# One packed word for two units: fewer register loads, fields taken by shift and mask

**Profile.** The page is one execution under the profiler, slowest core; times in us unless marked ns, Lnnn a source line. Parts: engine busy times, 40 slices in busy tenths (PEclk is TensorE's granted clock), DMA queues, the critical chain, the costliest instruction groups (busy, mean ns, idle before and its releaser), DMA issues.

```text
span 433.6 us, 8234 instructions
## 1 busy us (share of the span) xinstructions
PE 311.9 (72%) x2102; PEld 262.9 (61%) x2102; DVE 237.9 (55%) x1025; ACT 204.7 (47%) x606; POOL 224.7 (52%) x249
## 2 busy tenths in 40 slices
PE   7397797799649622027888888888887888888882
PEld 5175776587436511015777777777777777777771
DVE  4226869888886876962444445444444444433331
ACT  3254567667554300006565555555556556444440
POOL 5601400386678577767730377777777333233331
PEclk9859678978986665556999999999999999999997
DMA  8923003513111111111210012111211000001000
GB/s 215 311 64 97 1 0 99 136 51 89 34 47 42 39 46 53 53 47 53 61 34 2 21 52 60 53 58 55 59 53 56 25 20 26 26 19 33 22 25 18
DMA packets 26705, 24.42 MB, mean 56 GB/s; under 512 B 3987, under 2 KB 23587, under 8 KB 26662
## 3 DMA queue, kind: packets, MB, share of 16 engines
q0 software_dynamic: 6144, 13.32, 9.9%
q1 hardware_dynamic: 20518, 10.58, 9.1%
HBM read 15.14 MB, written 8.75 MB: 55 GB/s over the span
## 4 chain that ended last, share of the span: by engine, by line
PE 38%; issue 19%; POOL 18%; DVE 16%; DVEq 3%; ACT 2%; DMA 2%; POOLq 0%; ACTq 0%
PE at_ps L1240 17%; POOL sorted_rows L340 11%; PE wh_ps L1220 7%; DVE rows L1036 6%; PE at_ps L1238 4%; POOL rstd L349 4%; PE wh_ps L1107 3%; DVEq L1036 2%; DVE rows L610 2%; PE q_ps L1212 1%; DVEq L1017 1%; DVE bn L630 1%; DVE bn L638 1%; ACT wh L421 1%; POOL rows L370 1%
## 5 line engine op out<-in xcount | busy, mean ns | idle before, releaser
L527 ACT ACTIVATE hid<-wh_ps,unit_w 128x128 f32<-128x128 f32 x310 | 97.0, 364 | 103.3 <-PE wh_ps L1220 103.3
L1036 DVE SCALAR_TENSOR_TENSOR rows<-at_ps,rows 128x128 f32 x155 | 54.4, 351 | 126.1 <-PE at_ps L1240 125.4
L376 POOL DMA_INDIRECT out_x<-rows x64 | 62.6, 978 | 91.9 <-DVE rows L1036 82.5
L1240 PE MATMUL at_ps<-experts,hid 128*128 x620 | 105.7, 293 | 0.0
L1220 PE MATMUL wh_ps<-xnT,unit_w 128*128 x620 | 96.3, 279 | 0.5 <-DVE xnT L1029 0.5
L1240 PEld LDWEIGHTS at_ps<-experts,hid 128*128 128x128 f32 x620 | 81.2, 191 | 4.3
L1220 PEld LDWEIGHTS wh_ps<-xnT,unit_w 128*128 128x128 f32 x620 | 82.7, 194 | 1.1 <-issue 0.8
L340 POOL DMA_INDIRECT sorted_rows<-rows,pos x64 | 64.5, 1009 | 33.5 <-issue 17.3
L370 POOL DMA_INDIRECT rows<-sorted_rows,row_of x64 | 61.4, 959 | 20.8 <-issue 17.4
L1238 PE MATMUL at_ps<-experts,ones_bf 65*128 x155 | 35.0, 226 | 39.6 <-DVE rows L1036 37.9
L1238 PEld LDWEIGHTS at_ps<-experts,ones_bf 65*128 65x128 bf16 x155 | 15.2, 98 | 54.1 <-issue 54.1
(11 more groups left out here) (188 smaller groups left out, 407.6 us busy)
## 6 DMA issues: line engine op xcount, KB each, us to landing
xnT<-in_x SPq DMA_DIRECT2D x8, 512.0 KB, 4.6
adj_sb<-in_adj SPq DMA_DIRECT2D x8, 512.0 KB, 5.2
experts<-in_L_ffn_W SPq DMA_DIRECT2D x1, 1024.0 KB, 6.7
experts<-in_L_ffn_W SPq DMA_DIRECT2D x2, 512.0 KB, 8.0
sorted_rows<-rows,pos POOLq DMA_INDIRECT x64, 2.4
rows<-sorted_rows,row_of POOLq DMA_INDIRECT x64, 2.5
out_x<-rows POOLq DMA_INDIRECT x64, 2.2
w_raw<-in_L_gnn_W SPq DMA_DIRECT2D x1, 64.0 KB, 3.2
```

The costliest lines, as they stand in the source:

```text
L376: nc.gpsimd.indirect_dma_start(out=out_v, out_offset=bass.IndirectOffsetOnAxis(ap=rows[:, q + 1, TOK:TOK + 1].bitcast(I32), axis=0), in_=r ...
L527: last = nc.scalar.activation(hid[:, n % HR, c, :], wh_ps[:, n % 3, c * P:(c + 1) * P], ACT.Gelu, bias=unit_w[:, n % WR, B1 + c:B1 + c + 1])
L1036: nc.vector.scalar_tensor_tensor(out=o, in0=at_ps[:, n % 3, 0:P], scalar=rows_flat[:, bass.ds(cw + CW, 1)], in1=o, op0=ALU.mult, op1=ALU.a ...
L1240: last = nc.tensor.matmul(at_ps[:, n % 3, 0:P], hid[:, n % HR, c, :], experts[:, bass.ds(e, 1), W2C + c * P:W2C + (c + 1) * P], start=Fals ...
```

**Starting point.**

| | us |
|---|---|
| median of 3 runs (432.86 to 437.01) | 433.7 |
| the profiled execution, by the clock of the runs | 435.39 |
| its span in the profile | 433.6 |
| TensorE matmuls busy (share of the span) | 311.9 (72%) |
| VectorE busy | 237.9 (55%) |
| ScalarE busy | 204.7 (47%) |
| GpSimd busy | 224.7 (52%) |
| TensorE busy in the 60 us from 300 to 360, at granted clock 1.00 | 49.07 |

**Computes.**

```python
def _L0_gnn_ref(h, adj, W, a):
    Wh = jnp.matmul(h, W)
    s1 = jnp.einsum('bnf,f->bn', Wh, a[:Fout, 0])
    s2 = jnp.einsum('bnf,f->bn', Wh, a[Fout:, 0])
    e = jax.nn.leaky_relu(s1[:, :, None] + s2[:, None, :], negative_slope=ALPHA)
    attn = jax.nn.softmax(jnp.where(adj > 0, e, NEG_INF), axis=2)
    return jnp.matmul(attn, Wh)

def _L0_ffn_ref(x, gate_w, gate_b, W1, b1, W2, b2):
    probs = jax.nn.softmax(xf @ gate_w + gate_b, axis=-1)
    top2_vals, top2_idx = jax.lax.top_k(probs, 2)
    cw = jnp.zeros((N, Ee)).at[jnp.arange(N)[:, None], top2_idx].add(top2_vals)
    def step(acc, params):
        w1, bb1, w2, bb2, we = params
        h = jax.nn.gelu(xf @ w1 + bb1, approximate=False)
        y = h @ w2 + bb2
        return (acc + we[:, None] * y, None)
    ...

x = x + _L0_gnn_ref(_layernorm(x), adj, L0_gnn_W, L0_gnn_a)
x = x + _L0_ffn_ref(_layernorm(x), ...)
```

**Modification.** The table shrinks from three rows of 160 and more numbers to 80 words. A word holds a pair of units: in its lower ten bits expert and tile of the second unit, above them those of the first. TensorE and VectorE each load one word a pair. Each use of an expert or tile number takes its field from the word by shift and mask; VectorE works the offset of the row weights out from tile and expert. Weights are copied six units ahead in place of five, into a ring of eight buffers in place of six.

```diff
-AHEAD = 5
+AHEAD = 6
+WORDS = UP // 2
-WR = 6
+WR = 8
+FIELD = 1024
...
-        table = sb("table", [1, 3, UP + AHEAD], I32)
+        odd_units = sb("odd_units", [1, WORDS])
+        table = sb("table", [1, WORDS], I32)
...
+        def expert_in(word, k):
+            return within((word >> 10 if k == 0 else word) & (E - 1), E - 1)
+
+        def tile_in(word, k):
+            return within(word >> 13 if k == 0 else (word >> 3) & 127, NT)
...
-            nc.vector.tensor_scalar(value_cols[:, E:E + 1], part[:, :], 1.0, None, ALU.add)
+            nc.vector.tensor_scalar(value_cols[:, E:E + 1], part[:, :], float(E), float(E), ALU.mult, ALU.add)
...
-            nc.vector.tensor_copy(table[0:1, 0, 0:UP], wh_ps[0:1, 0, 0:UP])
-            nc.vector.tensor_copy(table[0:1, 1, AHEAD:AHEAD + UP], wh_ps[0:1, 1, 0:UP]).then_inc(table_step, 1)
+            nc.vector.tensor_copy(odd_units[0:1, :], wh_ps[0:1, 0, 1:UP:2]).then_inc(table_step, 1)
             table_wait(31)
-            nc.vector.scalar_tensor_tensor(out=table[0:1, 2, AHEAD:AHEAD + UP], in0=table[0:1, 1, AHEAD:AHEAD + UP],
-                                           scalar=float(ROW), in1=table[0:1, 0, 0:UP], op0=ALU.mult, op1=ALU.add)\
-                .then_inc(table_ready, 1)
+            nc.vector.scalar_tensor_tensor(out=table[0:1, :], in0=wh_ps[0:1, 0, 0:UP:2], scalar=float(FIELD),
+                                           in1=odd_units[0:1, :], op0=ALU.mult, op1=ALU.add).then_inc(table_ready, 1)
...
-            def numbers_of(n):
-                count = min(2, NU - n)
-                got = load_numbers(table[0:1, :, n + AHEAD:n + AHEAD + count])
-                return [got[k * count:(k + 1) * count] for k in range(3)]
+            def load_word(j):
+                return nc.values_load(table[0:1, j:j + 1], engines=[mybir.EngineType.DVE], min_val=0, max_val=WORD_MAX,
+                                      skip_runtime_bounds_check_because=BOUNDED)
...
-            def combine(n, tile, cw):
+            def combine(n, word):
+                tile = tile_in(word, n % 2)
+                e = expert_in(word, n % 2)
                 dve.wait_ge(down_done, n + 1)
...
-                nc.vector.scalar_tensor_tensor(out=o, in0=at_ps[:, n % 3, 0:P], scalar=rows_flat[:, bass.ds(cw + CW, 1)], in1=o,
-                                               op0=ALU.mult, op1=ALU.add).then_inc(o_added, 1)
+                nc.vector.scalar_tensor_tensor(out=o, in0=at_ps[:, n % 3, 0:P], scalar=rows_flat[:, bass.ds(tile * ROW + e + CW, 1)],
+                                               in1=o, op0=ALU.mult, op1=ALU.add).then_inc(o_added, 1)
...
-            early = load_numbers(table[0:1, 0, 0:AHEAD])
+            words = [load_word(j) for j in range(AHEAD // 2 + 1)]
...
+                if n + 2 + AHEAD < NU:
+                    words.append(load_word(j + 1 + AHEAD // 2))
+                if n + 1 < NU:
+                    combine(n + 1, words[j])
...
-            def up(n, tile):
+            def up(n, word):
+                tile = tile_in(word, n % 2)
...
-            def down(n, value):
-                e = within(value, E - 1)
+            def down(n, word):
+                e = expert_in(word, n % 2)
...
-                if n + 1 < NU:
-                    if n + 3 < NU:
-                        up(n + 3, tiles_of[1])
-                    next_experts = load_numbers(table[0:1, 0, n + 2:n + 4])
-                    next_tiles = load_numbers(table[0:1, 1, AHEAD + n + 4:AHEAD + n + 6])
-                    following = next_experts, next_tiles
-                    down(n + 1, experts_of[1])
+                if n + 3 < NU:
+                    up(n + 3, words[j + 1])
+                if n + 4 < NU:
+                    words.append(load_word(j + 2))
+                if n + 1 < NU:
+                    down(n + 1, words[j])
```

More of the change, by code:

```diff
@@ L37 @@
 ABSENT = -1000.0
+FIELD = 1024
+WORD_MAX = (NT * E + E - 1) * (FIELD + 1)
 HALF_MASK = -(2.0 ** 52)
@@ L41 @@
 WB = 3
-BOUNDED = "the table holds numbers of experts (0 to 7), of tiles (0 to 64) and offsets made of both"
+BOUNDED = "a word of the table holds two tiles (0 to 64) and two experts (0 to 7), a field each"
 EPS = 1e-5
@@ L1002, in _ @@
             dve.wait_ge(table_done, 1)
-            nc.vector.tensor_copy(table[0:1, 0, 0:UP], wh_ps[0:1, 0, 0:UP])
-            nc.vector.tensor_copy(table[0:1, 1, AHEAD:AHEAD + UP], wh_ps[0:1, 1, 0:UP]).then_inc(table_step, 1)
+            nc.vector.tensor_copy(odd_units[0:1, :], wh_ps[0:1, 0, 1:UP:2]).then_inc(table_step, 1)
             table_wait(31)
-            nc.vector.scalar_tensor_tensor(out=table[0:1, 2, AHEAD:AHEAD + UP], in0=table[0:1, 1, AHEAD:AHEAD + UP],
-                                           scalar=float(ROW), in1=table[0:1, 0, 0:UP], op0=ALU.mult, op1=ALU.add)\
-                .then_inc(table_ready, 1)
+            nc.vector.scalar_tensor_tensor(out=table[0:1, :], in0=wh_ps[0:1, 0, 0:UP:2], scalar=float(FIELD),
+                                           in1=odd_units[0:1, :], op0=ALU.mult, op1=ALU.add).then_inc(table_ready, 1)
             rows_flat = rows[:, :, :].rearrange("n t w -> n (t w)")
-            last_cw = NT * ROW + E - 1
             def copy_weights(n, e):
[L1014 to L1020, removed]
-            def numbers_of(n):
-                count = min(2, NU - n)
-                got = load_numbers(table[0:1, :, n + AHEAD:n + AHEAD + count])
-                return [got[k * count:(k + 1) * count] for k in range(3)]
+                nc.vector.tensor_copy(unit_w[:, n % WR, :], experts[:, bass.ds(e, 1), 0:W2C]).then_inc(weights_ready, 1)
+            def load_word(j):
+                return nc.values_load(table[0:1, j:j + 1], engines=[mybir.EngineType.DVE], min_val=0, max_val=WORD_MAX,
+                                      skip_runtime_bounds_check_because=BOUNDED)
             def copy_xnT(q):
@@ L1034, in combine @@
                     dve.wait_ge(o_added, n)
-                o = rows[:, bass.ds(within(tile, NT), 1), 0:P].rearrange("n o d -> n (o d)")
-                nc.vector.scalar_tensor_tensor(out=o, in0=at_ps[:, n % 3, 0:P], scalar=rows_flat[:, bass.ds(cw + CW, 1)], in1=o,
-                                               op0=ALU.mult, op1=ALU.add).then_inc(o_added, 1)
+                o = rows[:, bass.ds(tile, 1), 0:P].rearrange("n o d -> n (o d)")
+                nc.vector.scalar_tensor_tensor(out=o, in0=at_ps[:, n % 3, 0:P], scalar=rows_flat[:, bass.ds(tile * ROW + e + CW, 1)],
+                                               in1=o, op0=ALU.mult, op1=ALU.add).then_inc(o_added, 1)
             dve.wait_ge(table_ready, 1)
@@ L1041, in _ @@
             dve.wait_ge(experts_loaded, 48)
-            early = load_numbers(table[0:1, 0, 0:AHEAD])
+            words = [load_word(j) for j in range(AHEAD // 2 + 1)]
             for n in range(AHEAD):
-                copy_weights(n, early[n])
-            following = numbers_of(0)
+                copy_weights(n, expert_in(words[n // 2], n % 2))
             for q in range(3):
                 copy_xnT(q)
-            for n in range(0, NU, 2):
-                experts_of, tiles_of, cw_of = following
+            for j in range((NU + 1) // 2):
+                n = 2 * j
                 if n + AHEAD < NU:
[L1051 to L1057, removed]
-                if n + 1 + AHEAD < NU:
-                    copy_weights(n + 1 + AHEAD, experts_of[1])
-                following = numbers_of(n + 2)
-                combine(n + 1, tiles_of[1], cw_of[1])
+                    copy_weights(n + AHEAD, expert_in(words[j + AHEAD // 2], 0))
+                if j + 3 < NT:
+                    copy_xnT(j + 3)
+                combine(n, words[j])
+                if n + 1 + AHEAD < NU:
+                    copy_weights(n + 1 + AHEAD, expert_in(words[j + AHEAD // 2], 1))
+                if n + 2 + AHEAD < NU:
+                    words.append(load_word(j + 1 + AHEAD // 2))
+                if n + 1 < NU:
+                    combine(n + 1, words[j])
         @block.tensor
@@ L1198, in _ @@
             pe.wait_ge(table_step, 30)
+            for e in range(E):
+                nc.tensor.matmul(wh_ps[0:1, 0, 0:UP], value_cols[:, E:E + 1], units[:, e, :], start=(e == 0), stop=False)
             for e in range(1, E):
-                nc.tensor.matmul(wh_ps[0:1, 0, 0:UP], value_cols[:, e:e + 1], units[:, e, :], start=(e == 1), stop=(e == E - 1))
-            for e in range(E):
-                last = nc.tensor.matmul(wh_ps[0:1, 1, 0:UP], value_cols[:, E:E + 1], units[:, e, :], start=(e == 0),
+                last = nc.tensor.matmul(wh_ps[0:1, 0, 0:UP], value_cols[:, e:e + 1], units[:, e, :], start=False,
                                         stop=(e == E - 1))
@@ L1222, in up, with load_word @@
                 last.then_inc(up_done, 1)
[L1224 to L1227, removed]
-            def down(n, value):
-                e = within(value, E - 1)
+            def load_word(j):
```

(30 more changed lines are left out.)

**Forecast.** TensorE was taken to set the pace, idle only 0.44 us a pair; a load less (0.54) against shifts and masks (0.1 to 0.2) saves 0.35 to 0.44, over 77 pairs 27 to 34 us: 404 us, from 396 to 416.

**Outcome.** The edit saved 6.0% of the run time.

| | before | after |
|---|---|---|
| median, us | 433.7 | 408.4 (407.88 to 408.71, 4 runs) |
| ratio, 95% interval | 1 | 0.9402 [0.9352, 0.9452] |
| span of the profiled execution, us | 433.6 | 406.4 |
| first to last sum of VectorE (line 1036, after: 1037), us | 203.2 to 425.3 | 202.0 to 398.1 |
| that, through 77 pairs, us a pair | 2.88 | 2.55 |

The change takes 25 us off.

A forecast was written before the change was run, and what follows sets the result against it.

The forecast's parts named there:

- register loads on TensorE's own queue: Two loads ahead of a pair's second down-projection, 545 ns each, 1.09 us a pair; the up-projection's 0.61 us doesn't cover them.
- VectorE's sum: Named by the trace as releaser at TensorE's idle stretch; forecast not the cause, since the sum needed was long done.
- the gap: TensorE's one idle stretch in a pair, ahead of the second down-projection: 0.44 us of about 2.9 us.
- one load less frees 0.54 us a pair on TensorE: On TensorE's queue in the loop, leaving one load a pair gains about 0.54 us, a little more than the idle 0.44.
- shifts and masks add 0.1 to 0.2 us a pair: Unpacking fields from the word on TensorE was estimated to cost 0.1 to 0.2 us more a pair.
- The most serious danger named: Every dynamic address unpacks its field anew, ten or more instructions of some 55 ns a pair on TensorE: about 438 us.
- the gap is the most there is to win, 0.44 us a pair: TensorE works through all of a pair but 0.44 us idle; 0.35 to 0.44 us a pair should be saved.
- VectorE's shorter load pays for its longer arithmetic: VectorE's load of six numbers (1,457 ns) becomes one, covering added arithmetic; VectorE idles before most sums.
- building the table matters less than a microsecond: Before the loop, building the table changes by less than a microsecond, beside GpSimd's sorting, which sets the time there.

**Why the prediction was right, and which of its terms were not.**

The kernel was forecast at 404 us (396 to 416) and took 408.4. The main cause is the one named: register loads on TensorE's own queue. With the packed word on TensorE alone the kernel took 408.32 us, with it on VectorE alone 435.35 us; the kernel before, measured beside them, took 435.02.

**That VectorE's sum, named in the trace ahead of the gap, wasn't the cause: right.** Shortening VectorE's load alone left the gap (0.55 us in one pair, 40.3 us in all against 39.6) and its label in place.

**That one load less frees 0.54 us a pair on TensorE: too small.** I took 545 ns for the price of a load. It is the price of two numbers; a load of one is recorded with 302. From start to next start, the two old loads took 1.24 us and the new one takes 0.36, so 0.88 us a pair came free. One such load more, really used, brought the time back from 408.4 to 434.7 us (0.34 us a pair).

**That shifts and masks add 0.1 to 0.2 us a pair: too small as well.** Five separate ones came, and each holds the sequencer for 92 to 97 ns, not for its recorded 32 to 36: 0.48 us. Trading three of them for one more number in the load (243 ns) made the kernel faster, 405.0 against 408.4 us, which couldn't be if they cost 36 ns each. The most serious danger named was ten or more register instructions of 55 ns each, which would eat what the load gave and leave 438 us. By count half of it came, but by time nearly all, 0.48 us of 0.55; it did no harm because the load gave 0.88 and not 0.54.

**That the gap is the most there is to win, 0.44 us a pair: wrong.** The size was read from one pair; over the whole run the gap was 39.6 us, 0.51 a pair. And the rows outside it are not the matmuls' own time, as I took them. With constants in place of every register load and field on TensorE (it then multiplies by other tiles and experts than the table says) the kernel took 375.08 us, and as many matmuls filled 2.12 us a pair, against 2.42 counted as busy before the change. The sequencer was setting the pace of the whole loop: taking one semaphore item a pair off the old kernel, with all its loads left in, gave 427.24 us, and taking one off the changed kernel, where the gap is gone, 399.83.

So two terms were mis-sized, both by half or more, with opposite effect on the sum: by the items 0.88 less 0.48, that is 0.40 us a pair; 0.34 was measured, and 0.35 to 0.44 had been forecast. That the time fell into the range is luck as far as the sum goes: the two errors nearly cancelled. Of the difference between 0.40 and 0.34, part lies in items that at times take longer than their medians, more often after the change (between 240 and 340 us they add 0.10 us a pair after it and 0.05 before); what lengthens them wasn't traced.

**That VectorE's shorter load pays for its longer arithmetic: right.** With the packed word on both engines the kernel took 408.4 us, with it on TensorE alone 408.32, so VectorE's new arithmetic cost nothing. Its shorter load gained nothing either, until TensorE was relieved. With five semaphore items a pair off TensorE's queue, the kernel with the old table took 406.27 us, and its trace shows VectorE held by its load of six numbers (1,466 ns); with the packed word it took 377.64. Not all of these 28.6 us are VectorE's: TensorE's own items had been expected to hold the old table at 391 to 396 us, which leaves VectorE's load some 10 to 15, an estimate that no run isolates.

**That building the table matters less than a microsecond: right as far as it shows.** The loop's start moved by 1.2 us, and it moves by more between kernels that build the same table.

**What to carry to other kernels.**

Where addresses come from registers, list what the sequencer has to do in one turn of the loop, every register load, shift, address and extra wait, each from its start to the start of the next. These times add up to the turn by themselves; look whether each stays at its least from turn to turn. If they do, the sequencer sets the pace, and each item's time tells about what taking it off is worth, as it did here for a load (0.36 us by the list, 0.34 and 0.35 measured) and a semaphore item (0.106 by the list, 0.11 and 0.08 measured). Busy time of matmuls hides this limit; weight loads and a run with constant addresses show it. Packing fields into a word trades loads for shifts, at 0.48 us given for 0.88 here. A larger relief was elsewhere: removing waits that another wait covers, with the weights copied four units ahead in place of six and the turn of a tile placed later, took the changed kernel from 408.4 to 377.6 us without touching the arithmetic.

**What the runs showed that I had not expected.**

- A register load is priced mostly by the number: recorded with 302 ns for one and 545 for two on TensorE, with 305 for one and 1,457 for six (in three rows of two) on VectorE.
- Separate shifts and most semaphore items take 92 to 106 ns of TensorE's sequencer where 32 to 51 are recorded.
- An instruction with several waits gets an item for them on the sequencer. Five a pair cost 0.55 us, more than the five shifts and masks.
- TensorE's matmul rows stretch where its sequencer sets the pace: four matmuls of the up-projection read 0.70 us after the change, the first of them 0.37 where the others read 0.275, and 0.61 without register work. The stretch is counted as busy.
